# A perceiver layer: the loop over pairs written out, and self-attention's scaling moved from GpSimd to VectorE

### Which function is being tuned?

```python
def reference(x, ctx_1024, ...):
    x = x + xattn(layernorm(x), ctx_1024)   # 16 heads of 64, scores clipped to +-11, softmax over 1601
    x = x + attn(layernorm(x))              # 16 query heads, 4 key/value heads, rotary, causal, 64 tokens
    x = x + ffn(layernorm(x))               # top-1 of 8 experts, hidden 32, gelu
    return x

# inside attn
scores = jnp.where(causal, einsum(qg, k) * scale, -1e30)
probs = jax.nn.softmax(scores, axis=-1)     # exponential, sum, scaling: what the change moves
out = einsum(probs, v) @ Wo
```

### Which lines change?

The loop, which ran two iterations of code six times for pairs 2 to 13, is written out, so that all pairs are straight code with constant numbers. The exponential of self-attention moves on ScalarE from slot 24 to slot 23, its sum and reciprocal on VectorE from slot 25 to slot 24. The scaling of the 128x1024 tile, in two halves, leaves GpSimd's slot 0 of the next iteration and stands on VectorE in slot 25.

```diff
-            with engine.Fori(0, (PAIRS - 4) // 2) as two:
-                iteration(Iteration(2 * two + 2, 0, tiles=True, front=True, back=True, prep=True))
-                iteration(Iteration(2 * two + 3, 1, tiles=True, front=True, back=True, prep=True))
-            iteration(Iteration(PAIRS - 2, 0, tiles=True, front=True, back=True, prep=True))
+            for p in range(2, PAIRS - 1):
+                iteration(Iteration(p, p % 2, tiles=True, front=True, back=True, prep=True))
@@ GpSimd
-                        if it.back and i == 0:
-                            pool.wait_ge(att_sum_ready, s + 1)
-                            for h in (0, HEADS // 2):
-                                half = att_heads[:, h:h + HEADS // 2, :]
-                                nc.gpsimd.tensor_tensor(half, half, att_rsum[:, h:h + HEADS // 2].unsqueeze(2).broadcast_to([128, HEADS // 2, TOKENS]),
-                                                        ALU.mult).then_inc(att_ready, 1)
@@ ScalarE
-                    if it.front and i == 24:
+                    if it.front and i == 23:
                         act.wait_ge(shifted, r + 1)
                         nc.scalar.activation(att_heads, att_heads, ACT.Exp, scale=HEAD_DIM ** -0.5).then_inc(att_exp_ready, 1)
@@ VectorE
-                    if it.front and i == 25:
+                    if it.front and i == 24:
                         dve.wait_ge(att_exp_ready, r + 1)
                         nc.vector.reduce_sum(att_sum[:, :], att_heads, AX).then_inc(att_sum_step, 1)
                         dve.wait_ge(att_sum_step, r + 1)
                         nc.vector.reciprocal(att_rsum[:, :], att_sum[:, :]).then_inc(att_sum_ready, 1)
+                    if it.front and i == 25:
+                        dve.wait_ge(att_sum_ready, r + 1)
+                        for h in (0, HEADS // 2):
+                            half = att_heads[:, h:h + HEADS // 2, :]
+                            nc.vector.tensor_tensor(half, half, att_rsum[:, h:h + HEADS // 2].unsqueeze(2).broadcast_to([128, HEADS // 2, TOKENS]),
+                                                    ALU.mult).then_inc(att_ready, 1)
```

### Where does the old version spend its time?

How to read it: one execution, slowest core, us unless ns; L and a number is a source line. 1 busy time by engine, 2 the same in 40 slices (tenths; PEclk the granted TensorE clock), 3 DMA queues, 4 the chain that set the end, 5 groups by cost and what they waited for, 6 DMA issues and landing times.

```text
span 1668.0 us, 25432 instructions
## 1 busy us (share of the span) xinstructions
PE 1570.4 (94%) x7924; PEld 1280.5 (77%) x7924; DVE 1358.4 (81%) x2525; ACT 1148.5 (69%) x1476; POOL 762.3 (46%) x731
## 2 busy tenths in 40 slices
PE   7899999999999999999999999999999899999974
PEld 6677777787887778787787877777788777887853
DVE  5788988978889778988879897897888779897742
ACT  3676777776777766777677777767677677677632
POOL 4444543555444454643455453355543445462221
PEclk9999999999999999999999999999999999999985
DMA  4011110011110011111001111001101001100000
GB/s 156 21 36 34 36 34 18 22 35 39 34 38 34 3 38 35 37 34 38 14 23 37 35 37 35 18 21 35 39 34 38 26 10 37 34 15 14 17 15 2
DMA packets 21428, 52.30 MB, mean 31 GB/s; under 512 B 4329, under 2 KB 12690, under 8 KB 20882
## 3 DMA queue, kind: packets, MB, share of 16 engines
q1 hardware_dynamic: 21266, 50.32, 9.1%
HBM read 49.00 MB, written 1.18 MB: 30 GB/s over the span
## 4 chain that ended last, share of the span: by engine, by line
PE 54%; POOL 14%; issue 12%; DVE 10%; ACT 6%; DMA 1%; ACTq 0%; DVEq 0%; POOLq 0%; SPq 0%
PE score_ps L1030 20%; PE out_ps L1030 19%; POOL ctx L273 8%; DVE p_lo L841 4%; PE bank_a L1125 4%; ACT p_hi L731 2%; PE bank_a L1194 2%; POOL o_t L659 2%; PE bank_b L1081 2%; POOL rstd L267 2%; ACT L764 1%; PE bank_b L1114 1%; PE bank_a L1186 1%; PE bank_b L1186 1%; PE bank_a L1133 1%
## 5 line engine op out<-in xcount | busy, mean ns | idle before, releaser
L824 ACT ACTIVATE expo<-score_ps 128x1024 f32<-128x1024 f32 (+1 forms) x416 | 427.8, 1028 | 307.2 <-PE score_ps L1030 307.0
L841 DVE TENSOR_TENSOR p_lo<-expo,p_hi 128x1024 fp32r<-128x1024 f32 (+1 forms) x416 | 548.9, 1319 | 38.5 <-ACT p_hi L731 24.5
L731 ACT CAST p_hi<-expo 128x1024 fp32r<-128x1024 f32 (+1 forms) x416 | 433.8, 1043 | 36.7 <-DVE expo L1015 27.5
L1015 DVE TENSOR_SCALAR expo<-expo 128x1024 f32<-128x1024 f32 (+1 forms) x416 | 343.0, 825 | 110.9 <-ACT expo L824 109.9
L273 POOL TENSOR_SCALAR ctx<-ctx,neg_mean,rstd 128x127 f32<-128x127 f32 (+1 forms) x416 | 358.3, 874 | 3.2
L1030 PE MATMUL score_ps<-q_hi,xt_hi 128*128 128x512 f32 (+1 forms) x832 | 297.4, 439 | 11.0 <-issue 9.6
L1030 PE MATMUL out_ps<-p_hi,xh_hi 128*128 128x512 f32 (+1 forms) x832 | 263.1, 397 | 14.5 <-issue 7.2
L1030 PE MATMUL score_ps<-q_lo,xt_hi 128*128 128x512 f32 (+1 forms) x832 | 261.3, 396 | 0.0
L1030 PE MATMUL score_ps<-q_hi,xt_lo 128*128 128x512 f32 (+1 forms) x832 | 259.4, 393 | 0.0
L1030 PE MATMUL out_ps<-p_lo,xh_hi 128*128 128x512 f32 (+1 forms) x832 | 259.0, 393 | 0.0
L1030 PE MATMUL out_ps<-p_hi,xh_lo 128*128 128x512 f32 (+1 forms) x832 | 258.4, 392 | 0.0
(11 more groups left out here) (181 smaller groups left out, 1890.5 us busy)
## 6 DMA issues: line engine op xcount, KB each, us to landing
ctx<-in_ctx SPq DMA_DIRECT2D x32, 768.0 KB
shared<-recip_row SPq DMA_DIRECT2D x32, 512.0 KB, 3.7
kept_sb<-in_kept SPq DMA_DIRECT2D x1, 1412.0 KB
once_sb<-in_once SPq DMA_DIRECT2D x1, 1161.0 KB, 8.4
project_sb<-in_project SPq DMA_DIRECT2D x1, 1090.0 KB, 5.1
ctx<-in_ctx SPq DMA_DIRECT2D x32, 32.5 KB
xq<-in_x SPq DMA_DIRECT2D x16, 64.0 KB, 4.3
res<-in_x SPq DMA_DIRECT2D x16, 64.0 KB, 3.9
```

The lines of the kernel that those rows point to most:

```text
L731: nc.scalar.copy(p_hi[i % P_BUFFERS][0:m, :], e_buffer(parity, i)[0:m, :]).then_inc(p_hi_ready, 1)
L824: nc.scalar.activation(e_buffer(it.parity, i)[0:m, :], score_ps[i % 2][0:m, :], ACT.Exp).then_inc(exp_ready, 1)
L841: nc.vector.tensor_tensor(p_lo[k][0:m, :], e_buffer(parity, i)[0:m, :], p_hi[k][0:m, :].bitcast(f32), ALU.subtract).then_inc(p_lo_ready, 1)
L1015: nc.vector.tensor_scalar(e, e, float(np.exp(-CLIP)), float(np.exp(CLIP)), ALU.max, ALU.min).then_inc(clipped, 1)
```

### How long did it take before?

| | us |
|---|---|
| measured before, median of 3 | 1663.26 (1661.26 to 1665.21) |
| the profiled execution's own time | 1669.84 |
| its span in the trace | 1668.0 |
| TensorE busy | 1570.4 (94%) |
| VectorE busy | 1358.4 (81%) |
| ScalarE busy | 1148.5 (69%) |
| GpSimd busy | 762.3 (46%) |

### What was predicted before the run?

TensorE was taken to bound the kernel, idling at pair borders. Back edges 12.5 us, first-kind borders 6.5 and tail about 1 make 20 us off 1663.26: 1643 us, 8 times in 10 between 1632 and 1656.

### Faster or slower?

New time over old: 0.9819, so faster.

The changed kernel takes 1633.74 us (median of 4 runs, 1632.41 to 1636.17) against 1662.42 us before: ratio 0.9819, 95% interval 0.9802 to 0.9836, so 28.7 us less. The profiled execution took 1632.41 us, its span is 1630.6 us. The profiled execution of before was itself 7 us above its median, so the two spans differ by more than the medians. Beside the first four experiments the kernel before took 1663.17 us in the median, and beside the last two 1665.35; ratios are to the one beside the run.

A forecast was written before the change was run, and what follows sets the result against it.

The forecast's parts named there:

- three terms of the sum: Savings: 5 back edges 12.5 us, 9 borders of the first kind 6.5 us, the tail about 1 us.
- TensorE bounds the kernel and loses its time at the borders between pairs: TensorE is busy 84.23 of 85 us inside a pair; it idles 1.76 and 3.24 us at two borders.
- Ordinary borders, forecast 0.7 us each: 9 borders where the first transpose waits 1.46 us for GpSimd's scaling: about 0.7 us saved each, 6.5 us together.
- 1.0 us of idle time: TensorE's idle time kept at each border after the change, 0.3 of it the wait already there.
- the delay of p_lo behind the earlier sum: On VectorE, 1.46 us of sum and reciprocal stand ahead of p_lo, which comes some 0.75 us late.
- The strongest way to the other side: Crowded slots 23 to 25: p_lo over 2 us late at all 14 borders, gaps only lag; 1672 us; slower 0.04.
- The stretched clip: VectorE's clip beside GpSimd's scaling takes 2.38 us, elsewhere 0.68; 1.70 us comes back, so VectorE's border load hardly grows.
- Back edges, forecast 2.5 us each: TensorE's unexplained stands of 2.02 and 1.23 us at the loop's jump go: 5 times about 2.5, 12.5 us.
- The rival in the prediction: Back edges' gaps are lag that returns elsewhere; part of the 1672 us case, no separate chance; slower 0.04.
- The earlier sum: Sum and reciprocal on VectorE, 1.46 us, a slot earlier beside the last q_lo, ahead of the low part TensorE wants.
- The tail, forecast 1 us: At the end, where little else runs, a halved scaling and one handover less give about 1 us.

The follow-up runs named there:

- the first four experiments: Loop alone written out, 1655.88 us; softmax alone moved, 1656.12; written out with sum early, scaling on GpSimd, 1671.96; changed kernel with exponential and sum not moved, 1624.38.
- the last two: Kernel before with only the scaling moved to VectorE's slot 25, loop kept: 1648.12 us; changed kernel with two back edges in place of none: 1641.91 us.

### Why was the prediction right?

It named 1643 us, with 1632 to 1656 as its range; 1633.74 lies near the low end. It forecast 20 us less and 28.7 were measured. The direction and the places were right, and three terms of the sum were too small, all to the same side. Six kernels beside before and after put the parts apart (medians in us, ratio to the kernel before with its interval). The time of a pair, in what follows, is that from TensorE's first transpose of `att` in one iteration to that in the next.

| softmax of self-attention | loop | written out |
|---|---|---|
| as before, scaling on GpSimd | 1663.2 | 1655.9, 0.9955 (0.9939 to 0.9972) |
| scaling on VectorE, nothing earlier | 1648.1, 0.9898 (0.9865 to 0.9931) | 1624.4, 0.9762 (0.9738 to 0.9786) |
| the full move, exponential and sum a slot earlier too | 1656.1, 0.9957 (0.9944 to 0.997) | 1633.7, 0.9819 (0.9802 to 0.9836) |
| exponential and sum earlier, scaling on GpSimd | not run | 1672.0, 1.0045 (1.0023 to 1.0067) |

The sixth kernel is the changed one with a loop of four iterations a pass, so with 2 back edges in place of 5: 1641.9 us, 0.986 (0.9838 to 0.9883).

**The main cause** of the 28.7 us is that the scaling left GpSimd, so that TensorE's transposes no longer wait for it, together with the jumps being gone from the borders. In straight code the scaling's move alone takes 1655.9 to 1624.4 us, 31.5 us, of which the pairs show 1.6 us each (97.64 to 96.03), and two pairs with a hold-up of GpSimd 4.9 us more. Writing out the loop with GpSimd's scaling in place gives 7.3 us, and moving exponential and sum a slot earlier takes 9.4 us back: 7.3 + 31.5 - 9.4 is 29.4, the gain against the 1663.17 us that the kernel before took beside these. In the other order the shares are others: with the loop kept the scaling's move gives 15.1 us (17.2 against the kernel before beside that run), and writing out the loop after it 23.7. The scaling is the larger part when the loop goes first, and neither gives the whole alone.

**TensorE bounds the kernel and loses its time at the borders between pairs: right.** In the changed kernel it idles 0.27 of 10 us there, and pairs take 96.57 us where they took 97.7 at ordinary borders and about 99.9 or more at back edges.

**Ordinary borders, forecast 0.7 us each: 1.15 measured.** The wait of 1.46 us for GpSimd went, as forecast. What was to be left was 1.0 us of idle time, and it was 0.31 and 0.27 us. The step that missed was the delay of p_lo behind the earlier sum, taken as 0.75 us; the trace shows 0.27. The strongest way to the other side, a p_lo over 2 us late at every border, did not come about with the scaling on VectorE; with the early sum and the scaling on GpSimd it did, with waits of 2.3 us at all 14 borders.

**The stretched clip is the price of GpSimd's scaling on VectorE: right.** Before, the clip beside it took 2.38 us against 0.68 elsewhere. Straight code with the sum a slot earlier and the scaling still on GpSimd showed the same thing on p_lo, 3.42 us against 1.21, and took 1672.0 us. So the scaling on GpSimd costs either way: late, TensorE waits 1.46 us for it behind the context's normalisation; in time, it stops VectorE for about 2.2 us. The Trainium skill, "SBUF — State Buffer", on who interferes with whom, says that VectorE and GpSimd share a port pair as an exclusive lock held for a whole instruction, which a VectorE instruction with two inputs in SBUF also needs against a GpSimd instruction that reads there. This case agrees in the amount: the 2.21 us that p_lo lost are about the 2.04 us that the two halves of the scaling took. By the profile p_lo had started 0.30 us before the scaling and yet was the one to be held up, so which of the two gets the ports first is not shown.

**Back edges, forecast 2.5 us each: 3.5 measured,** the five pairs of before being 17.6 us above five times 96.57. That the edge goes with the loop was right. The size was read from TensorE's idle time around the gap, 2.02 and 1.23 us, less 1.0 us thought to remain, which is 2.2 us where the sum has about 2.5 (and its 9 borders of 0.7 us are 6.3 us where it has 6.5). Only about 0.6 remains. Idle time also understates what a gap costs: a wait of 0.27 us moved the matmuls behind it by 0.55. And behind some gaps the matmuls ran slower: from 600 to 610 us, at the back edge whose pair took 101.20 us, the granted clock was 0.80, while from 806 to 816 us, behind one of 99.99, it was 1.00. The rival in the prediction, that these gaps are lag which returns elsewhere, is refuted: with the loop alone written out the ordinary time per pair stays at 97.64 us and the back edges' 99.9 are gone, and 2 back edges in place of 5 cost 8.2 us over straight code where 5 cost 22.4.

**The two parts are not additive, which the prediction had only by implication.** The loop alone gives 7.3 us, the three moves of the softmax alone 7.1, together 28.7. While GpSimd's scaling stands there, the halt of TensorE at a back edge gives GpSimd time to finish, so the wait of 1.46 us is hidden at five borders, and a back edge costs only 2.2 us more than an ordinary one (99.9 against 97.7). Once the scaling is on VectorE a back edge costs 4.1 to 4.5 us, and the removal of the five 22.4 us. The rest of the gap, some 3 to 5 us, fits with hold-ups of GpSimd's normalisation, which reach TensorE as waits of 4.07 and 5.35 us in single pairs of the two kernels with the late scaling on GpSimd. In straight code with the scaling on VectorE a like hold-up, 18.13 us in place of 13.74 for the 13 tiles at a border, made no transpose wait. How often such a hold-up comes, and so its share of the medians, was not measured.

**The earlier sum was seen as a cost, and rightly, but its worth was never asked.** With the scaling on VectorE it is a loss of 0.54 us a pair, 9.4 us in straight code and 8 us in the loop. VectorE is busy 9.97 of 10 us there, so a sum a slot earlier puts 1.46 us ahead of the p_lo that TensorE needs next. With the sum behind that p_lo the wait of 0.27 us is gone and the transposes have their tile in time all the same: the changed kernel without these two moves takes 1624.4 us.

**The tail, forecast 1 us: 6.7 us in the profiled executions,** from the first transpose of pair 14 to the end, 262.6 against 255.9. The wait for the last scaling shortened only from 7.11 to 6.72 us. 4.4 us sit in two earlier pairs (98.23 to 96.55 and 91.50 to 88.76 us), at whose ends TensorE waited 2.04 and 1.88 us for GpSimd's scaling before and does not after, and where the clock fell before, to 0.83 from 1500 to 1510 us, and stayed at 1.00 in the same pair after (1475 to 1510 us). The last 1.9 us are in the last stretch, which differs by 4.6 us between kernels with the same work there, so they cannot be put down to the change. All this is of single executions, and how much of it the medians hold is open.

### What carries over to other kernels?

Work on GpSimd that another engine waits for has two prices, its lateness and the VectorE instruction that it stops; look for both in the rows of the pair, and try the work on VectorE even where VectorE looks full. A back edge of a loop can halt TensorE, ScalarE and VectorE, and its price is read from the distance between like instructions and not from one engine's gap; it can hide another wait, so take the two away together before judging either. When a change shifts several operations, measure each shift: here a part of it cost a third of what the whole gained.

### What did the hardware show that was not expected?

A back edge costs 4.1 to 4.5 us of kernel time where nothing hides it (none, 2 and 5 of them: 1633.7, 1641.9 and 1656.1 us). In the four kernels with a loop TensorE has 1.77 to 2.53 us before its first matmuls for which the profile shows no cause; in the kernel before, ScalarE stands 3.16 and VectorE 2.37 us at the one near 805 us. GpSimd does not stand there: its scaling starts at 805.36 us, directly behind its last normalisation. The clock may fall behind an edge: with 2 back edges, one left it at 1.00 and its pair took 100.28 us, the other was followed by 0.66 and pairs of 101.09 and 98.11, against 96.6. Around one (the DMA queues of the kernel before, 801.5 to 806.5 us: packets, MB, share) instructions are being fetched, 5 packets in 5 us:

```profile
q8 instruction: 2, 0.03, 2.9%
q14 instruction: 3, 0.02, 1.7%
```

In 10 us at an ordinary border (700 to 710 us) there is one such packet, and in 10 us at a border of the changed kernel (790 to 800 us) none. The Trainium skill, "Runtime: NRT & Kernel Launch", under instruction fetch, says that a taken branch to code outside the small fetched window waits for that code to be fetched; the packets beside the gap agree, though no run here changed the size of a jump's target alone.

The time of a GpSimd instruction depends on the order of the other engines' work. The normalisation of 13 tiles at a border takes 14.26 us in straight code with the scaling on GpSimd and the sum late, and 11.65 us with only ScalarE's exponential and VectorE's sum a slot earlier; with the scaling on VectorE it is 13.74 and 11.65. One tile's normalisation takes 0.46 us in the median and up to 4.17 us before, and the changed kernel's longest is 3.00 us:

```profile
L273 POOL TENSOR_SCALAR ctx<-ctx,neg_mean,rstd x416: 450/457/4173, 15.2 to 1499.9; 128x127 f32<-128x127 f32 x128, 65x127 f32<-65x127 f32 x11
```

(the line's instructions in the kernel before; shortest, median and longest in ns).
